# Weighted one-hot blocks of an edge sum: one instruction per chunk in place of two per group

## The diff under test

Before, `marks` writes the one-hot pattern of a group's four chunks with one instruction and `weigh` multiplies the four blocks by the weights with a second; `marks` stands ahead of the group's `add`, `weigh` behind it. After, `windows` makes the four blocks with four instructions, each of which compares and multiplies with a scalar for each partition, all of them behind the `add`. TensorE is told with the fourth.

```diff
@@ -1203,9 +1203,8 @@
 
             rel_v, ew_v = flat(rel_t[:, :, :]), flat(ew_t[:, :, :])
 
-            def window(q, k, t):
-                V.tensor_scalar(S[:, k, :], iota_w[:, 0:WIN], rel_v[:, t], ew_v[:, t],
-                                ALU.is_equal, ALU.mult).then_inc(q.window, 1)
+            def window(k, t):
+                return V.tensor_scalar(S[:, k, :], iota_w[:, 0:WIN], rel_v[:, t], ew_v[:, t], ALU.is_equal, ALU.mult)
 
             def add(q, base, j):
                 to = acc[:, :, bass.ds(base, WIN)]
@@ -1224,7 +1223,7 @@
                     with dve.Fori(0, QUADS) as i:
                         for k in range(RING):
                             dve.wait_ge(pre.used, (ps * QUADS + i) * RING + k + 1)
-                            window(pre, k, bass.ds(i * RING + k, 1))
+                            window(k, bass.ds(i * RING + k, 1)).then_inc(pre.window, 1)
                         for j in range(NR):
                             base = base_of(bass.ds(i * NR + j, 1))
                             dve.wait_ge(pre.used, (ps * QUADS + i + 1) * RING + (j + 1) * GT)
@@ -1240,24 +1239,15 @@
                 dve.wait_ge(s_next, n_pre * 3 + 1)
                 dve.sem_inc(s_over, 1)
 
-            shape = [128, GT, WIN]
-
-            def marks(n):
-
-                return mark(V.tensor_tensor(S[:, n % NR * GT:(n % NR + 1) * GT, :],
-                                            iota_w[:, 0:WIN].unsqueeze(1).to_broadcast(shape),
-                                            rel_t[:, n, :].unsqueeze(2).to_broadcast(shape), ALU.is_equal))
-
-            def weigh(n, marked):
-                need(marked)
-                place = S[:, n % NR * GT:(n % NR + 1) * GT, :]
-                V.tensor_tensor(place, place, ew_t[:, n, :].unsqueeze(2).to_broadcast(shape),
-                                ALU.mult).then_inc(main.window, 1)
+            def windows(n):
+
+                for c in range(GT):
+                    last = window(n % NR * GT + c, slice(n * GT + c, n * GT + c + 1))
+                last.then_inc(main.window, 1)
 
             dve.wait_ge(main.used, RING)
-            marked = [marks(n) for n in range(NR)]
             for n in range(NR):
-                weigh(n, marked[n])
+                windows(n)
             dve.wait_ge(s_turned, 1)
             V.tensor_copy(b1_t[:, :], ps_b1).then_inc(s_b1_t, 1)
 
@@ -1266,11 +1256,9 @@
                 base = base_of(slice(n, n + 1))
                 dve.wait_ge(main.used, RING + (n + 1) * GT)
                 dve.wait_ge(main.acc, n + 2)
-                if n + NR < NG:
-                    marked = marks(n + NR)
                 add(main, base, n % 2)
                 if n + NR < NG:
-                    weigh(n + NR, marked)
+                    windows(n + NR)
 
             def split_low(load, which, n):
                 high, done = ((s_hi1, s_split1), (s_hi2, s_split2))[which - 1]
```

## What the kernel has to compute

```python
def gnn(xn, src, dst, w, weight, bias):            # xn = layernorm(x)
    support = xn @ weight                          # 3125 x 256
    msgs = support[src] * w[:, None]
    return segment_sum(msgs, dst, 3125) + bias

x = x + gnn(layernorm(x), src, dst, edge_weight, weight, bias)
# experts: gate logits, top 2, softmax; hidden 1024, gelu; b1, b2
x = x + ffn(layernorm(x))
```

## Where the time went without the edit

| what | before |
|---|---|
| time, median of 3 runs (lowest to highest) | 873.82 us (873.75 to 877.44) |
| span of the profiled execution (its own time was not recorded apart from it) | 868.5 us |
| busy: TensorE matmuls (PE), GpSimd (POOL), VectorE (DVE), ScalarE (ACT) | 711.3, 605.7, 487.2, 346.4 us |
| 416 gathers of 128 rows, POOL, L671 | 431.8 us busy, median 0.947 us of one |
| the longest gather, which starts at 34.6 us, under VectorE's first 16 blocks | 3.52 us |
| PE waiting for gathers, for VectorE's `acc`, in `ps_agg` | 60.0 us (22 times), 4.0 us (4 times) |
| VectorE waiting for `ps_agg` before it makes an `S` | 171.9 us (66 times) |

### One profiled run, no edit

The page is one execution under the profiler, slowest core; times in us unless marked ns, Lnnn a source line. Parts: engine busy times, 40 slices in busy tenths (PEclk is TensorE's granted clock), DMA queues, the critical chain, the costliest instruction groups (busy, mean ns, idle before and its releaser), DMA issues. The chain is left out here.

```text
span 868.5 us, 15446 instructions
## 1 busy us (share of the span) xinstructions
PE 711.3 (82%) x5265; PEld 697.9 (80%) x5265; DVE 487.2 (56%) x1331; ACT 346.4 (40%) x629; POOL 605.7 (70%) x605
## 2 busy tenths in 40 slices
PE   0067579877199899896699999999999987699992
PEld 0067578776199899896699999999999987699992
DVE  6514212344334568675335787963557788657772
ACT  4302000101034436343224555562556663358771
POOL 6377777777777777787777778777778886143343
PEclk9999999998589999997799999999999999889997
DMA  8897774697478867786678789886776994856762
GB/s 227 258 362 206 192 210 142 177 274 210 113 217 256 251 206 233 232 227 198 157 234 260 251 272 267 271 261 199 231 261 186 260 261 132 263 147 166 207 152 38
DMA packets 120960, 188.17 MB, mean 217 GB/s; under 512 B 20450, under 2 KB 93021, under 8 KB 120752
## 3 DMA queue, kind: packets, MB, share of 16 engines
q0 software_dynamic: 34208, 68.88, 29.0%
q1 hardware_dynamic: 54796, 67.31, 26.6%
q10 hardware_dynamic: 31876, 50.97, 18.8%
HBM read 134.16 MB, written 52.85 MB: 215 GB/s over the span
## 5 line engine op out<-in xcount | busy, mean ns | idle before, releaser
L671 POOL DMA_INDIRECT G<-xn_d,src_t x416 | 431.8, 1038 | 141.4 <-issue 111.2
L923 PE MATMUL ps_agg<-S,G 128*128 128x48 f32 x1664 | 251.1, 316 | 60.9 <-DMA G<-xn_d,src_t 60.0
L923 PEld LDWEIGHTS ps_agg<-S,G 128*128 128x128 f32 x1664 | 248.3, 236 | 65.1 <-issue 61.2
L842 ACT ACTIVATE hf<-ps_h,b_t 128x256 f32<-128x256 f32 x264 | 110.6, 470 | 227.5 <-PE ps_h L1051 215.0
L1051 PE MATMUL ps_h<-y_hi,w_hi 128*128 128x256 f32 x528 | 152.1, 288 | 2.6 <-DVE y_lo L1495 1.6
L1051 PE MATMUL ps_h<-y_hi,w_lo 128*128 128x256 f32 x528 | 149.0, 282 | 0.0
L1051 PE MATMUL ps_h<-y_lo,w_hi 128*128 128x256 f32 x528 | 148.4, 281 | 0.0
L1501 DVE TENSOR_TENSOR h_lo<-hf,h_hi 128x512 fp32r<-128x512 f32 x132 | 90.5, 692 | 85.1 <-ACT h_hi L845 83.5
L1247 DVE TENSOR_TENSOR S<-iota_w,rel_t 128x192 f32<-128x192 f32 x104 | 36.8, 359 | 179.2 <-PE ps_agg L923 171.9
L1279 DVE TENSOR_TENSOR w_lo<-w_raw,w_hi 128x1024 fp32r<-128x1024 f32 x104 | 124.6, 1222 | 0.5 <-ACT w_hi L800 0.4
L800 ACT ACTIVATE w_hi<-w_raw 128x1024 fp32r<-128x1024 f32 x104 | 101.9, 1047 | 49.5 <-PE ps_agg L923 49.5
(11 more groups left out here) (197 smaller groups left out, 609.8 us busy)
## 6 DMA issues: line engine op xcount, KB each, us to landing
w_raw<-in_L_ffn_W ACTq DMA_DIRECT2D x48, 1024.0 KB, 6.8
y_d<-fill SPq DMA_DIRECT2D x30, 388.5 KB, 6.0
yg<-y_d SPq DMA_DIRECT2D x35, 259.0 KB, 6.0
y_d<-fill SPq DMA_DIRECT2D x32, 259.0 KB, 9.6
G<-xn_d,src_t POOLq DMA_INDIRECT x416, 4.1
y_d<-fill SPq DMA_DIRECT2D x48, 129.5 KB, 5.3
w_raw<-in_L_ffn_W SPq DMA_DIRECT2D x4, 1024.0 KB, 12.0
r_d<-ost SPq DMA_DIRECT2D x12, 256.0 KB, 6.3
```

What stands on the lines that cost most here:

```text
L671: pool.indirect_dma_start(G[:, k, :], None, xn_d, bass.IndirectOffsetOnAxis(src_t[:, n, c:c + 1], 0)).then_inc(main.gathered[n % NR], 16)
L842: nc.scalar.activation(hf[:, j % 2, m, :], ps_h[:, j % 2, m * T:(m + 1) * T], ACT.Gelu, bias=b1_t[:, e * KH + c:e * KH + c + 1]).then_inc( ...
L923: return nc.tensor.matmul(ps_agg[:, k // GT % 2, m * WIN:(m + 1) * WIN], G[:, k, m * 128:(m + 1) * 128], S[:, k, :], start=start, stop=stop)
```

## On the chip

Change in run time: +0.71%.

The kernel after takes 878.44 us (median of 21 runs, 873.92 to 883.79), the kernel before 872.92 us (21 runs, 866.82 to 877.44). The ratio is 1.0071, with a 95% interval of 1.0052 to 1.0089: slower, by some 6 us. The profiled execution after took 880.5 us, its span is 878.8 us.

What follows compares the result with a forecast made beforehand. GpSimd's gathers were taken to bound the first stretch and TensorE the later one, not VectorE. The terms summed to near zero, with about half a microsecond of delay allowed, giving 874 us, range 867 to 882.

Steps and rivals of the forecast that it cites:

- VectorE's turn for a group, 0.79 us, becomes between 0.15 us shorter and 0.45 us longer: VectorE's turn per group: 0.25 us plus 0.4 to 1.0 us, or -16 to +47 us of VectorE's time over 104 groups.
- Hardly any of the longer turn lies on the path: VectorE's blocks are made eight groups ahead, after waiting 172 us for TensorE; late stretch leaves VectorE 39 of 120 us idle.
- The sum's earlier place is worth little: In each group's turn on VectorE, the sum starts 0.28 us earlier, but TensorE seldom waits for it.
- GpSimd's gathers set the pace in the first stretch, TensorE later: First stretch: GpSimd busy 53.2 of 70 us, VectorE 17.5; later: TensorE busy 119.0 of 120 us, VectorE 80.7.
- Sum: near zero: Whole kernel: the effects together come to near zero, with about half a microsecond of delay allowed.
- The strongest way to the other side: First stretch: four instructions in a row lengthen each of some 170 gathers by 0.05 us, moving the end by 8.5 us.

## Afterwards

### Why the prediction was right and wrong

The prediction gave 874 us, 867 to 882, and no change as the likeliest case (0.60); slower by over 0.5% had 0.23. Measured are 878.44 us and a ratio of 1.0071 (1.0052 to 1.0089). The range held the time, the likeliest case was not the one that came. That the range held it is in part luck: its upper end came from a delay of the gathers in the first stretch, by other instructions than the ones that caused it.

The main cause of the measured outcome: GpSimd's gathers, which follow one another with pauses of 0.30 us from the first to the last, are held up longer by VectorE's large instructions with two inputs in SBUF. Up to 635 us a gather caught by the first of two such instructions was let in between them in 9 of 9 cases before, and held through both in 9 of 10 cases after. GpSimd's busy time rose from 605.7 to 615.7 us for the same instructions. With one short instruction put ahead of each of the large ones, and nothing else of the change undone, the kernel took 873.91 us, a ratio of 1.0017 (0.9995 to 1.0038): of the 0.71% that the change cost, 0.54 points went (two measurements, each with an interval of 0.2 points to either side). No kernel without such holds was slower than 1.0039, and none of the four with them was under 1.0060. The hold through two is not all of it. With an idle reduction added to each turn of the kernel before, no gather was held through two, yet the gathers took 439.0 us (431.8 before, 440.6 after the change) and the ratio was 1.0039 (1.0011 to 1.0068): when gathers begin earlier in single large instructions, that lengthens them too.

Point by point:

- *VectorE's turn for a group, 0.79 us, becomes between 0.15 us shorter and 0.45 us longer.* Right: 1.11 us, 0.32 us longer. The estimate of 0.1 to 0.25 us for one of the new instructions held too; four take 0.94 us together, the last one's 0.30 us included, so 0.21 us from one to the next.
- *Hardly any of the longer turn lies on the path.* Borne out as far as this: with two of the four instructions left out VectorE was busy 482.1 us, less than the 487.2 of before, and the kernel was about as slow as with all four (1.0060, 1.0034 to 1.0086); with the short instructions ahead of the large ones VectorE was busy 530.9 us and the loss was gone within the interval. But VectorE's longer turn is not free: with the idle reduction just told, which made VectorE as busy as the change does, the ratio was 1.0039. In its profile that is again longer gathers; no run separated the moment at which they begin from the length of the turn.
- *The sum's earlier place is worth little.* Right: with the two old instructions both moved behind the sum the ratio was 0.9978 (0.9955 to 1.0002).
- *GpSimd's gathers set the pace in the first stretch, TensorE later.* Half right. TensorE is busy nearly all the time later, but GpSimd has no slack there either: it issues one gather 0.30 us after the last, before and after. What makes gathers longer is not made up again, and it came in the later part: up to 250 us GpSimd did 164 instructions in both kernels, from 250 to 640 us 275 in place of 282.
- *Sum: near zero.* This is the step that failed: some 6 us were measured. It took TensorE alone to set the pace later and counted VectorE's time alone, and not what VectorE's other instructions do to GpSimd once different instructions stand ahead of them. The page of before had a hint: the gathers' mean was 1,038 ns with a median of 947 ns.
- *The strongest way to the other side: four instructions in a row hold up the gathers, 882 us.* It had the right engine and a time 3.6 us above the measured one, but the wrong instructions and the wrong stretch: a gather beside the four new instructions took 0.94 to 0.95 us, as before. The Trainium skill (SBUF — State Buffer, section Who interferes with whom) says that tensor-scalar instructions in their two-port modes can contend with GpSimd; here the trace shows it on the other side, in `S` instructions of up to 0.75 us beside a median of 0.302 us (all 61 that take over 0.4 us end within 0.03 us of the end of a gather, or of a send of rows, which is a DMA of the same kind). That this was not the cause is shown by four scalar-tensor-tensor instructions in their place, which were slower still (1.0093, 1.0057 to 1.0129).

How the delay of the gathers becomes time at the end is seen in the two profiled executions. As GpSimd goes from gather to gather with pauses of one length, each longer gather puts off all that follow. The last one starts at 652.6 us before and at 661.9 after, so 9.3 of the 10.3 us between the two spans (868.5 and 878.8 us) are there by then; what follows takes 215.9 and 216.9 us. The other kernels fit, with one profile each: the last gather starts at 651.7 us with the two old instructions both behind the sum (ratio 0.9978), at 656.4 with the short instructions (1.0017), at 660.7 with the idle reduction (1.0039), and at 663.3 to 668.4 in the other three with new instructions in the turns (1.0060 to 1.0130).

TensorE's mean granted clock (1 is full speed) was lower as well, 0.939 in 21 runs after and 0.944 in 32 runs before. It made no gather wait, as GpSimd's pauses stayed at 0.30 us, and with the short instructions it was 0.939 too, at nearly the time of before. No run separated what it costs behind the last gather.

Open is why the kind of the `S` instructions decides whether a gather is let in. Both kinds of new instructions, and both two and four of them, gave the hold-up, at boundaries that are otherwise the same (the second `w_lo` starts 0.08 us before the first ends in either kernel). After 635 us, where these `S` instructions no longer run, all six gathers and sends caught by such pairs were let in, in every kernel. Tensor-tensor instructions do not always let one in: at the start of the kernel before, one gather of 3.52 us was held through ten of them in a row. And as the short instructions stood ahead of the first large one as well as between the two, the runs do not tell which place matters.

### What to carry to other kernels

When two engines share a way to SBUF, cost a change not only by the time of the changed instructions but by what stands next to them: look for instructions of the other engine whose mean lies well above their median, and see which instruction they end behind. An engine that is only 70% busy can still have no slack; look at whether its pauses are all of one length. And where large instructions with two SBUF inputs follow one another beside GpSimd's gathers, a short instruction between them can be cheaper than none.

### What the runs showed of the hardware that was not expected

- A gather caught by a 1.22 us subtraction with two SBUF inputs ended 0.82 to 0.83 us after the subtraction's end. Where two such instructions, or one and an addition of the bias, followed one another it was either let in between them or held through both; up to 635 us gathers and sends were let in 9 of 9, 9 of 9 and 10 of 10 times in the three kernels that make `S` with tensor-tensor instructions, and 1 of 10, 0 of 11, 0 of 11 and 1 of 11 times in the four that make it with a tensor-scalar or scalar-tensor-tensor instruction for each chunk. Later, without these instructions, it was 6 of 6 in all of them.
- With a tensor reduction of 128 x 32 (0.18 us, one SBUF input) ahead of each of them it was let in 11 of 11 times.
- Among sixteen tensor-tensor instructions of 128 x 192 in a row one gather took 3.52 us: it was held through ten of them. Among 32 of the new instructions over 7.13 us the gather in its place took 0.97 us.
- An engine busy 70% of the span set the pace: 454 gathers and sends with pauses of 0.30 to 0.32 us and one longer wait.
